# Linear attention and a mixture of experts in one kernel: queries expanded by transfers, and a new order of the work

### Which function is being tuned?

```python
q, k = relu(q) + 1e-6, relu(k) + 1e-6
kv = cumsum(einsum('bhld,bhle->bhlde', k, v), axis=2)
num = einsum('bhld,bhlde->bhle', q, kv)
den = max(einsum('bhld,bhld->bhl', q, cumsum(k, axis=2)), 1e-6)
x = x + (num / den) @ out_w.T + out_b          # q, k, v from layernorm(x)
probs = softmax(layernorm(x) @ router_w.T)     # top 2 of 8 experts
h = gelu(layernorm(x) @ w1[e].T)               # 128 -> 512
x = x + sum over both experts of prob * (h @ w2[e].T)
```

### What was edited?

The features are put in another order within each group of 32 (feature first, then head), by a permutation of the weights on the host: the rows of one head are then every fourth partition. Batches 1 to 3 get their expanded queries by four transfers each, from `qT` to `q_exp`, issued by SyncE; the zeros in between are written once, by GpSimd for the second buffer, and by VectorE's expansion of batch 0 for the first. The loads of w1 and w2 now stand behind batch 1's transfers in the queue. The row numbers of the first three tiles are read into registers ahead of the waits for the sorts. A small GELU on ScalarE stands after batch 2's exponential. PSUM banks and the order of the work change on every engine.

```diff
-VW = HD + TB * G * GW
+VW = 1 + TB * G * GW
+def channel_order():
+    g, e, m = np.meshgrid(np.arange(G), np.arange(HD), np.arange(M), indexing="ij")
+    return (HD * (M * g + m) + e).reshape(-1)
@@ SyncE, after the loads of x for batches 2 and 3
+            def expand_q(b):
+                sp.wait_ge(s_q, b + 1)
+                if b == 1:
+                    sp.wait_ge(s_set_pool, 8)
+                else:
+                    sp.wait_ge(s_qx, M)
+                    sp.wait_ge(s_scp, PAIRS * (b - 1))
+                for m in range(M):
+                    sp.dma_start(q_exp[m::M, b % 2, m, :], qT[m::M, b % 2, :]).then_inc(s_spread[b], 16)
+            expand_q(1)
             sp.dma_start(w1[:], w1T).then_inc(s_w1, 16)
             sp.dma_start(w2[:], w2T).then_inc(s_w2, 16)
...
+            for b in range(2, B):
+                expand_q(b)
...
+            table_ready(sp, 0)
+            first_rows = [row_of(j) for j in range(EARLY_ROWS)]
...
-                row = sp.value_load(tile_row[0:1, bass.ds(j, 1)], min_val=0, max_val=E * CAP - P)
+                row = first_rows[j] if isinstance(j, int) and j < len(first_rows) else row_of(j)
@@ GpSimd
             front_scale(0)
+            pool.memset(q_exp[:, 1], 0.0).then_inc(s_set_pool, 1)
+            residual_bias(0)
             front_scale(1)
-            residual_bias(0)
+            product(0)
...
             back_scale(1)
-            sort(0, 0, 2)
             product(3)
-            sort(0, 2, 8)
+            sort(0, 0, 8)
             sort(1, 0, 3)
             back_scale(2)
             sort(1, 3, 8)
             back_scale(3)
             sort(2, 0, 8)
-            send(0, 0, 0)
             sort(3, 0, 8)
@@ ScalarE
             back_exp(2)
+            load_gelu()
             rows_out(0, 0)
@@ TensorE, in score and in its program
-                    pe.wait_ge(s_qx, M * (b + 1))
+                    if b == 0:
+                        pe.wait_ge(s_qx, M)
+                    else:
+                        pe.wait_ge(s_spread[b], 16 * M)
...
             pe.wait_ge(s_rdr, 3)
+            front_q(3)
+            pe.wait_ge(s_rdr, 3)
             back_rank(0)
-            pe.wait_ge(s_rdr, 3)
-            front_q(3)
             score(2, 1)
@@ VectorE
-            expand_q(0, 0, 2)
-            front_statistics(2)
-            expand_q(0, 2, M)
+            expand_q(0, 0, M)
+            front_v(0)
             scan(0)
             front_q(1)
-            front_v(0)
...
-            expand_q(1, 0, M)
...
-            expand_q(2, 0, 2)
             back_shift(0)
             front_v(2)
-            expand_q(2, 2, M)
...
+            scan(3)
             back_shift(1)
+            front_q(3)
             route(0, 13, ROUTE)
-            scan(3)
-            front_q(3)
-            expand_q(3, 0, 2)
+            den_max(3)
+            route(1, 0, 13)
             front_v(3)
-            expand_q(3, 2, M)
...
```

More of the change, by code:

```diff
@@ L63 @@
 RING = 12
+EARLY_ROWS = 3
+def channel_order():
+    g, e, m = np.meshgrid(np.arange(G), np.arange(HD), np.arange(M), indexing="ij")
+    return (HD * (M * g + m) + e).reshape(-1)
 def constants():
@@ L69, in constants @@
     tok = (np.arange(NT)[None, :, None] * P + i[:, None, None] + T * np.arange(TOPK)[None, None, :])
-    head = i // HD
-    head32 = (head[:, None] == np.arange(32)[None, :])
+    head = i // GW * M + i % M
+    head32 = ((head // M * (32 // G) + head % M)[:, None] == np.arange(32)[None, :])
     cols = [
@@ L127, in block_kernel @@
         w2 = sb("w2", [P, E * HC * D])
-        spread_den = sb("spread_den", [P, TB, HEADS, HD])
+        spread_den = sb("spread_den", [P, TB * G, HD, M])
         earlier = sb("earlier", [P, P], BF16)
@@ L140, in block_kernel @@
         feature_eps = sb("feature_eps", [P, 1])
+        gelu_first = sb("gelu_first", [P, 1])
         xn = sb("xn", [P, TB, D])
@@ L225, in block_kernel @@
         s_q, s_k, s_keps, s_v, s_qx = sem("s_q"), sem("s_k"), sem("s_keps"), sem("s_v"), sem("s_qx")
+        s_spread = [sem(f"s_spread{b}") for b in range(B)]
         s_ktp, s_kt, s_stp, s_odd, s_state = sem("s_ktp"), sem("s_kt"), sem("s_stp"), sem("s_odd"), sem("s_state")
@@ L235, in block_kernel @@
         s_sort = [sem(f"s_sort{b}") for b in range(B)]
-        s_cnt, s_tab, s_pad = sem("s_cnt"), sem("s_tab"), sem("s_pad")
+        s_cnt, s_tab, s_pad, s_gelu = sem("s_cnt"), sem("s_tab"), sem("s_pad"), sem("s_gelu")
         s_xs = [sem(f"s_xs{i}") for i in range(RING)]
@@ L246, in block_kernel @@
         QKV_WEIGHTS, WEIGHTS = 2, 4
-        XT_B = (Y_B, X_B, X_B, X_B)
+        XT_B = (Y_B, Y_B, Y_B, X_B)
         KEY_B = (0, Y_B, X_B, Y_B)
         QUERY_B = (1, X_B, Y_B, X_B)
-        VALUE_B = (NUM_B, Y_B, X_B, X_B)
-        K_TOK_B = (NUM_B + 1, Y_B, Y_B, X_B)
+        VALUE_B = (NUM_B, X_B, X_B, Y_B)
+        K_TOK_B = (NUM_B + 1, X_B, Y_B, X_B)
         STATE_B = (X_B, X_B, X_B, X_B)
-        DEN_B = (Y_B, X_B, Y_B, Y_B)
+        DEN_B = (Y_B, Y_B, Y_B, X_B)
         OUT_B = (Y_B, X_B, Y_B, X_B)
-        X2T_B = (Y_B, Y_B, X_B, Y_B)
-        LOGIT_B = (Y_B, Y_B, Y_B, Y_B)
-        RANK_B = (Y_B, Y_B, Y_B, X_B)
+        X2T_B = (Y_B, Y_B, Y_B, Y_B)
+        LOGIT_B = (Y_B, Y_B, X_B, X_B)
+        RANK_B = (Y_B, X_B, Y_B, X_B)
         SET_V, SET_MASK, SET_BQ, SET_BV, SET_SPREAD, SET_ROWS, SET_ALL = 1, 3, 4, 5, 6, 8, 10
@@ L286, in v_diag @@
             return v_exp[:, b % 2].rearrange("p (m c) -> p m c", c=VW)[:, :, 0:TB * G * GW].rearrange(
-                "p m (r c) -> p m r c", c=GW)[:, :, :, 0:HD]
+                "p m (r e x) -> p m r e x", e=HD, x=M)[:, :, :, :, 0]
         def slot(c):
@@ L332, in _, with row_of @@
                 sp.dma_start(results_v[B - 1][:, k], padding[:, 0:D].unsqueeze(1).to_broadcast([P, TB, D])).then_inc(s_zero, 16)
+            for b in range(2, B):
+                expand_q(b)
+            def row_of(j):
+                return sp.value_load(tile_row[0:1, bass.ds(j, 1)], min_val=0, max_val=E * CAP - P)
             def load(j, t, m):
-                table_ready(sp, j)
+                if isinstance(j, int) and j >= len(first_rows):
+                    table_ready(sp, j)
                 if isinstance(j, int) and j == 0:
@@ L452, in _ @@
             front_scale(0)
+            pool.memset(q_exp[:, 1], 0.0).then_inc(s_set_pool, 1)
+            residual_bias(0)
             front_scale(1)
-            residual_bias(0)
+            product(0)
             residual_bias(1)
             front_scale(2)
-            product(0)
             product(1)
@@ L460, in _ @@
             residual_bias(2)
-            residual_bias(3)
             back_scale(0)
             product(2)
+            residual_bias(3)
             back_scale(1)
-            sort(0, 0, 2)
             product(3)
-            sort(0, 2, 8)
+            sort(0, 0, 8)
             sort(1, 0, 3)
@@ L472, in _ @@
             sort(2, 0, 8)
-            send(0, 0, 0)
             sort(3, 0, 8)
-            for j in range(1, 18):
+            for j in range(0, 18):
                 send(j, j % RING, j // RING)
@@ L557, in back_exp, with load_gelu @@
                 act.activation(expd[:], below[:], ACT.Exp).then_inc(s_exp, 1)
+            def load_gelu():
+                act.activation(gelu_first[:], power[:, 0:1], ACT.Gelu).then_inc(s_gelu, 1)
             def rows_out(j, t):
@@ L580, in _ @@
             keys_eps(1)
+            score_out(0, 1)
             rden_out(0)
-            score_out(0, 1)
             front_norm(2, 0, TB)
@@ L585, in _ @@
             keys_by_token(1)
+            score_out(1, 0)
             front_k(2)
+            front_norm(3, 0, TB)
             keys_eps(2)
-            score_out(1, 0)
-            front_norm(3, 0, 2)
             rden_out(1)
@@ L594, in _ @@
             back_x2T(0)
-            front_norm(3, 2, 4)
             back_logits(0)
@@ L606, in _ @@
             back_logits(1)
+            keys_by_token(3)
             back_exp(1)
-            keys_by_token(3)
             score_out(3, 0)
+            rden_out(3)
             score_out(3, 1)
-            rden_out(3)
             back_norm(2, 0, TB)
@@ L625, in _ @@
             rows_out(3, 3)
-            hidden(2, 2)
-            rows_out(4, 4)
-            hidden(3, 3)
+            for j in range(2, 4):
+                hidden(j, j)
+                rows_out(j + 2, j + 2)
+            hidden(4, 4)
             back_exp(3)
-            rows_out(5, 5)
-            for j in range(4, 18):
+            rows_out(6, 6)
+            for j in range(5, 18):
                 hidden(j, j)
@@ L686, in chunk_states @@
                 pe.wait_ge(s_v, b + 1)
-                v_by_tile = v_diag(b).rearrange("p m (t g) e -> p t g m e", t=TB)
+                v_by_tile = v_diag(b).rearrange("p m (t g) e -> p t g e m", t=TB)
                 def outer(t, first, last, n):
                     for g in range(G):
-                        v = v_by_tile[0:n, t, g].unsqueeze(1).to_broadcast([n, last - first, M, HD])
```

(139 more changed lines are left out.)

### Where does the old version spend its time?

One profiled execution on the slowest core, in us unless ns is written; L12 is line 12 of the kernel. 1 busy time (PEld: TensorE's weight loads), 2 busy tenths in 40 slices (PEclk: granted clock), 3 DMA queues, 4 the chain that ended last, 5 costly groups with the idle time before them and its releaser, 6 DMA issues.

```text
span 173.4 us, 7323 instructions
## 1 busy us (share of the span) xinstructions
PE 156.6 (90%) x2656; PEld 130.6 (75%) x2656; DVE 118.2 (68%) x416; ACT 79.2 (46%) x150; POOL 90.9 (52%) x95
## 2 busy tenths in 40 slices
PE   7897999998999998975599999989799999999991
PEld 2343577577775865764499989979799999999981
DVE  6799696599786669868766487784354444436774
ACT  2144782857476541830385833333333443453310
POOL 5285038033004877871477277777777654456600
PEclk9999999999999999995589999999999999999999
DMA  5999900000000112111142134332343433106757
GB/s 171 270 332 427 334 27 4 4 4 4 4 6 4 35 55 64 40 62 35 46 110 81 47 85 113 116 107 77 99 110 110 105 83 83 53 26 181 203 153 224
DMA packets 19938, 17.74 MB, mean 102 GB/s; under 512 B 2605, under 2 KB 18351, under 8 KB 19648
## 3 DMA queue, kind: packets, MB, share of 16 engines
q1 hardware_dynamic: 17728, 13.03, 25.5%
q0 software_dynamic: 2176, 4.25, 7.5%
HBM read 10.91 MB, written 6.62 MB: 101 GB/s over the span
## 4 chain that ended last, share of the span: by engine, by line
PE 52%; issue 13%; DMA 11%; POOL 10%; DVE 9%; SPq 2%; ACT 1%; POOLq 0%; DVEq 0%
PE ps L851 15%; PE ps L836 14%; POOL sorted_rows L424 6%; PE ps L749 4%; DMA xs<-sorted_rows 3%; PE ps L722 2%; PE ps L827 2%; DMA sorted_rows<-padding 2%; POOL results L439 2%; DMA q_exp<-results 2%; PE ps L661 2%; PE ps L737 2%; PE ps L692 2%; DMA x_tok<-x 2%; DMA results<-ys,dest 2%
## 5 line engine op out<-in xcount | busy, mean ns | idle before, releaser
L439 POOL DMA_INDIRECT results<-ys,dest x36 | 36.7, 1018 | 19.0 <-DVE ys L1329 9.5
L851 PE MATMUL ps<-w,hid 128*128 x312 | 41.7, 277 | 1.6 <-DVE ys L1329 0.7
L836 PE MATMUL ps<-xsT,w1e 128*128 128x128 f32 x312 | 42.5, 281 | 0.3 <-issue 0.3
L424 POOL DMA_INDIRECT sorted_rows<-rows,slots x32 | 32.3, 1009 | 15.8 <-issue 8.6
L851 PEld LDWEIGHTS ps<-w,hid 128*128 128x128 f32 x312 | 37.9, 192 | 2.4 <-issue 2.4
L836 PEld LDWEIGHTS ps<-xsT,w1e 128*128 128x128 f32 x312 | 39.3, 198 | 0.5 <-issue 0.5
L564 ACT COPY xsT<-ps 128x128 f32<-128x128 f32 x39 | 10.4, 266 | 43.1 <-PE ps L827 41.9
L1311 DVE COPY w1e<-w 128x512 f32 x39 | 17.4, 445 | 14.8 <-issue 11.8
L1329 DVE TENSOR_SCALAR ys<-ps,xs 128x128 f32<-128x128 f32 x39 | 13.5, 347 | 16.3 <-PE ps L851 16.3
L570 ACT ACTIVATE hid<-ps 128x512 f32<-128x512 f32 x39 | 23.5, 602 | 1.7 <-PE ps L836 1.0
L527 ACT ACTIVATE scores<-ps 128x2048 f32<-128x2048 f32 x8 | 15.0, 1878 | 7.6 <-PE ps L722 7.6
(11 more groups left out here) (138 smaller groups left out, 226.5 us busy)
## 6 DMA issues: line engine op xcount, KB each, us to landing
xs<-sorted_rows SPq DMA_DIRECT2D x39, 65.5 KB, 1.9
w<-w1T SPq DMA_DIRECT2D x1, 2048.0 KB, 10.7
w<-w2T SPq DMA_DIRECT2D x1, 2048.0 KB, 15.1
q_exp<-results SPq DMA_DIRECT2D x8, 256.0 KB, 4.1
x_tok<-x SPq DMA_DIRECT2D x4, 256.0 KB, 3.6
out<-x SPq DMA_DIRECT2D x3, 256.0 KB, 3.5
results<-ys,dest POOLq DMA_INDIRECT x36, 2.3
sorted_rows<-padding SPq DMA_DIRECT2D x8, 65.5 KB
```

What stands on the lines that cost most here:

```text
L424: pool.indirect_dma_start(out=sorted_rows[:, :], out_offset=bass.IndirectOffsetOnAxis(ap=slots[:, t, k:k + 1], axis=0), in_=rows[:, t, k, ...
L439: pool.indirect_dma_start(out=results[:, :], out_offset=bass.IndirectOffsetOnAxis(ap=dest[t][:, 0:1], axis=0), in_=ys[t][:], in_offset=Non ...
L836: mm = pe.matmul(ps[:, HID_B + t % 2, P * c:P * c + P], w1e[t % W1S][:, P * c:P * c + P], xsT[t % 2][:], start=True, stop=True)
L851: mm = pe.matmul(ps[:, RES_BS[t % 2], 0:D], hid[t % 2][:, P * c:P * c + P], w2[:, bass.ds(w + D * c, D)], start=(c == 0), stop=(c == HC - 1))
```

### What were the times without the change?

| what | value |
|---|---|
| median of 3 runs | 175.56 us |
| the profiled execution: its time, its span | 175.18 us, 173.4 us |
| TensorE busy, share of the span | 156.6 us, 90% |
| VectorE busy | 118.2 us, 68% |
| of it: the 16 expansions of the queries (L1080) | 8.3 us |
| GpSimd busy | 90.9 us, 52% |
| ScalarE busy | 79.2 us, 46% |
| the chain that ended last | TensorE 52%, issue 13%, DMA 11%, GpSimd 10%, VectorE 9% |

### What happened to the run time?

New time over old: 1.041, so slower.

The kernel got slower: 182.44 us (median of 4 runs, 181.33 to 183.45) against 176.36 us before (4 runs), a ratio of 1.041 (95% interval 1.037 to 1.046). Executions of one kernel fall into a fast group and a slower one that starts some 1.5% above its fastest; every ratio here compares fast executions alone, so it is not the quotient of the two medians. The profiled execution took 181.33 us, with a span of 179.5 us against 173.4 us.

A forecast was written before the change was run, and what follows sets the result against it. TensorE was taken to set the pace through attention and the hand-over to the experts to hold the end: 175.6 - 1.0 - 0.9 + 0.2 = 173.9, less 0.9 for the clock gives 173.0 us, range 169.8 to 176.2.

The forecast's parts named there:

- start later but are long in place by 76 us: Loads of w1 and w2, moved later in the queue: in place before the experts need them, no cost counted.
- the clearing and the bias addition: GpSimd at the start, ahead of batch 1's scale: may cost about 1 us, partly hidden; counted as 0.2 us.
- TensorE sets the pace through attention: Attention, 30 to 40 us: TensorE busy 9.74 of 10 us, so little of VectorE's 6 us less work shows.
- The expansions themselves: Twelve query expansions leave VectorE, about 6 us of work; their transfers lead by several microseconds and should not be waited for.
- 1.9 us counted before the clock: Hand-over to the experts: 1.0 us from early row numbers plus 0.9 us from GELU's table.
- The row numbers in registers: Hand-over: reading three row numbers ahead of the wait lets tile 1 follow tile 0 at once, about 1 us.
- GELU's table: ScalarE's first GELU: loading the table in idle time takes 0.84 us and perhaps 0.46 us out; counted 0.9 us together.
- the last scatter no longer held the first tile: Hand-over: sixteen scatters in a row, the last landing in 2.36 us, then first row tiles 2.71 us, while TensorE starves.
- the clock's gain: Hand-over at a higher granted clock than the 0.71 of 82 to 92 us: a further 0.9 us.
- the prediction's strongest counter-case: Sorts start 2 us later behind the delayed start and projection, the gap grows as much: 176.5 us; no separate chance.
- the priced way to the slow side: The hand-over gap grows by as much as the sorts' 2 us later start: 176.5 us; no separate chance.

### Why was the prediction wrong?

The forecast was 173.0 us, a little faster, from a sum over the hand-over from attention to experts. The kernel took 182.44 us against 176.36 us.

**The main cause is the place of the weight loads, which the prediction dismissed.** It said that the loads of w1 and w2 "start later but are long in place by 76 us", and put them at nothing. As to the consumer that was right, and it was the wrong question. The 4 MB moved from before 22 us, where TensorE fetched only its first block of instructions of the span (at 20.96 us), to 21.5 to 37 us, where in the kernel before it was busy 98% of the time and fetched a block every 3.3 to 3.9 us. These blocks of 16 KB come over the same DMA engines. Beside the weights two of them started 7.5 and 6.2 us behind the ones ahead of them, and TensorE stood still for 1.19 us and 3.22 us, once in the middle of equal instructions with no semaphore to wait for; both times it went on 1.4 to 1.5 us behind the landing of a block. Behind the second gap the granted clock was at half for 3.4 us. With the loads alone put back ahead of the first transfers of queries, the kernel took 176.05 us, 1.012 times before in place of 1.041: about 5.1 us of the loss. With nothing but a wait that makes the loads as late added to the kernel before, that kernel took 178.50 us, 1.023 times. The step that failed is that loads which are needed only later cost nothing when they start later.

**The clearing on GpSimd was mis-sized.** The prediction counted 0.2 us for the clearing and the bias addition that now stand ahead of batch 1's scale, since it asked only what GpSimd's own queue would delay. They ran beside VectorE's four normalisations of batch 0, which head the chain: the clearing from 6.12 to 7.91 us, the bias addition from 8.16 to 9.43 us. The four took 3.33 us in place of 1.11 us; two of them ended just behind the clearing, and the last just behind the bias addition. With the weights already put back, moving the clearing 3 us earlier took the ratio from 1.012 to 0.994, roughly 3.1 us. The trace gives VectorE's part as 2.2 us. What the rest is stays open: GpSimd's second scale comes earlier too, and with the clearing late TensorE's granted clock was at half from 10.4 to 13.9 us, where it was full with the clearing early. No run tells these apart in the time.

**"TensorE sets the pace through attention" was right, and the prediction did not apply it to the new layout.** The values now lie scattered, one head's features 4 elements apart and the heads 513 apart, and TensorE reads 32 of them as moving operand for the chunk states: 1.49 us a batch in place of 0.93 us. With neighbouring elements they took 0.93 us. That is 2.2 us of work in four batches; taken away in the kernel without the other two losses, it moved the ratio from 0.994 to 0.991, which isn't resolved in the time. With all three losses away the kernel took 172.70 us, 0.991 times before (0.987 to 0.996), where the forecast was 0.985 (173.0 of 175.6 us). VectorE's write of the values went from 0.69 to 1.07 us as well, so that with the slowed normalisations its busy time fell by only 2.7 us.

**The expansions themselves did as forecast.** The transfers took 2.3 us to land and TensorE waited for none; the matmuls that read them are as long as before (0.375 us median, 0.374 us before).

**The hand-over gave 1.3 us, of 1.9 us counted before the clock.** From the last scatter's start to the first down projection it was 11.1 us before and 9.9 us after. The row numbers in registers worked: from the last scatter to the first load of rows 2.6 us in place of 3.4 us, and the second tile no longer waited by itself for 1.6 us. GELU's table did not come in idle time, as the prediction took from the change's intent. The chain of waits after runs through the load of it (start us, us, what):

```profile
89.25 0.21 DVE below L1240
...
89.48 0.24 ACT expd L589
...
89.73 1.28 ACT L593
...
91.03 0.20 ACT gelu_first L593
91.23 0.16 ACT xsT L600
...
91.43 3.72 PE ps L876 x16
```

The rows were now there when batch 2's exponential was, and the copy of the first tile (L600) stood behind the table load. A load of 1.28 us left the first GELU's way and came into the first copy's. So the last scatter no longer held the first tile, as the prediction had it; TensorE's numerators of batch 3 (with the late gaps of 0.87 and 1.14 us in them), VectorE's choice of experts for batch 2 and the table load did. Nor did the clock's gain reach the first tiles. The stretch at half speed is 6.8 us long (88.1 to 94.9 us), where the kernel before had 10.2 us (77.6 to 87.9 us), but it still covers the up projections of the first two tiles: 3.72 us for their 16 matmuls, before 3.27 us, where 8 take 1.06 us at full speed. The 0.9 us counted for that did not show.

**The scatters began later, as the prediction's strongest counter-case had it.** They start 1.4 us late (56.88 against 55.48 us) even in the kernel with the weights and the clearing put back, behind the projection and the product now ahead of them; but without the product between them the last of these sixteen starts 20.4 us behind the first, in place of 22.0 us, and so 0.2 us earlier than before. The gap did not grow by the late start, so the priced way to the slow side was not the one taken.

### What carries over to other kernels?

A bulk load has a price even when nobody needs it yet: ask not only when its data is wanted but what runs on the DMA engines meanwhile, and an engine's own program is among it. A gap put down to issue inside a row of equal instructions is the sign, and it ends just behind the landing of a block of instructions; saturated DMA engines beside it say what made the block late. Let such loads run before the engine fetches its first blocks. When work is moved to an idle engine, look at what its neighbour does in that very window, and when a layout changes, look at every instruction that reads it, not only at the one that it was made for.

### What did the runs show of the hardware?

- TensorE used a block of instructions about every 4 us here (before: one packet of 16 KB each in the windows at 24, 27, 31 and 35 us). With the DMA engines 97% busy it ran dry for 1.1 to 3.2 us at a time (1.08 to 3.77 us over the four traces with late weights). In all eight traces every gap of 0.3 us and more put down to issue between 14 and 90 us ends 1.2 to 1.5 us behind the landing of a block, and no two blocks start less than 3.3 us apart. Why blocks are late without a bulk load (gaps of 0.9 and 1.4 us at 71 to 77 us, DMA engines 15% busy, with the weights and the clearing early) no run shows. An estimate: 5,312 TensorE instructions in 22 blocks are some 240 a block, and a row of 64 numerators with its weight loads is 128 of them in 0.86 us, so that a long row uses up a block in 1.6 us, faster than blocks come. The Trainium skill, "Runtime: NRT & Kernel Launch", section Instruction fetch mechanics, has the program refilled in blocks of 16 KiB by a DMA queue of the sequencer's own, with a cost that is "mostly hidden". The trace agrees on the size. Hidden the cost was for most blocks, not for those beside the weights, nor for those ahead of long rows of numerators.
- A GpSimd memset of 1.79 us stretched single VectorE normalisations (128x128, f32, buffer to buffer) from 0.34 us to as much as 1.81 us, and a GpSimd addition of 1.27 us stretched another to 1.28 us, while both GpSimd instructions kept their time. The Trainium skill, "SBUF — State Buffer", section Who interferes with whom, has it that a `tensor_scalar` in a mode that uses two ports shares a pair with GpSimd, and that whoever comes second blocks for the whole instruction. The trace agrees: the stretched instructions end 0.1 to 0.2 us behind GpSimd's (8.00 and 8.07 us behind 7.91 us, 9.52 us behind 9.43 us); VectorE's statistics beside the moved memset kept their 0.87 us.
- The matmuls of the chunk states, whose moving operand repeats 32 f32 elements, take 238 ns (median over their shapes) when these are 16 bytes and more apart, and 193 to 196 ns when they are neighbours (in rows of eight in the kernel before, all 32 in the runs that read them so).
- ScalarE's table load took 1.28 us in each of the traces in which it is shown, wherever it stood.
